# Feed-forward branch in the last group's steps, six banks for the first projections, row tiles of 32 queries of four heads

## The diff under test

The feed-forward branch leaves the part ahead of the first step and is worked off in four rounds of two tiles in the steps of the last group, in the bank of the projections, which is free there. Its products are now made of three float32r matmuls from `xT_hi` and `xT_lo`, so the float32 copy of the transposed x is gone. Each tile's result is added to `acc` on its own:

```diff
+
+GATE_AT = {0: (2, 4), 1: (2, 5), 2: (3, 6), 3: (4, 1), 4: (5, 4), 5: (5, 6), 6: (6, 6), 7: (6, 7)}
+SHIFT_AT = {0: (2, 5), 1: (4, 2), 2: (5, 7), 3: (6, 8)}
+EXPS_AT = {0: (3, 0), 1: (4, 2), 2: (6, 0), 3: (7, 0)}
+SCALE_AT = {0: (3, 0), 1: (4, 2), 2: (6, 0), 3: (7, 1)}
+LOW_AT = {0: (3, 1), 1: (4, 3), 2: (6, 1), 3: (7, 2)}
+LOW_HI_AT = {0: (3, 2), 1: (4, 4), 2: (6, 2), 3: (7, 4)}
+LOW_LO_AT = {0: (3, 2), 1: (4, 4), 2: (6, 1), 3: (7, 3)}
+FFN_AT = {0: (3, 5), 1: (3, 6), 2: (4, 5), 3: (4, 8), 4: (6, 2), 5: (6, 4), 6: (7, 4), 7: (7, 9)}
+ADD_AT = {0: (3, 5), 1: (3, 5), 2: (4, 5), 3: (5, 1), 4: (6, 3), 5: (6, 5), 6: (7, 5), 7: (7, 8)}
...
+            def add_ffn(n):
+                dve.wait_ge(ffn_out, n + 1)
+                if ADD_AT[n] >= (n, n + 3):
+                    dve.wait_ge(acc_added, FFN_GROUP * NT + n + 1)
+                else:
+                    dve.wait_ge(acc_added, (FFN_GROUP - 1) * NT + n + 1)
+                dve.tensor_tensor(acc[:, n, :], proj_ps[:, :], acc[:, n, :], ALU.add).then_inc(ffn_added, 1)
+
```

The gate products and the output products on TensorE:

```diff
+            def gate_in(n):
+
+                b = n % FFN_TILES
+                if n == 0:
+                    pe.wait_ge(aw_split, 1)
+                    pe.wait_ge(cos_done, rope_index(PASSES - 1, PAIR - 1, 1, UNITS - 1) + 1)
+                elif b == 0:
+                    pe.wait_ge(ffn_added, n)
+                tokens = slice(n * P, (n + 1) * P)
+                for k in range(KT):
+                    pe.matmul(gate_ps[:, b, :], xT_hi[:, k, tokens], aw_hi[:, k, :], start=(k == 0), stop=False)
+                    pe.matmul(gate_ps[:, b, :], xT_hi[:, k, tokens], aw_lo[:, k, :], start=False, stop=False)
+                    last = pe.matmul(gate_ps[:, b, :], xT_lo[:, k, tokens], aw_hi[:, k, :],
+                                     start=False, stop=(k == KT - 1))
+                last.then_inc(gated_in, 1)
+
+            def turn_low(r):
+                pe.wait_ge(gate_step, 8 * r + 8)
+                for b in range(FFN_TILES):
+                    last = pe.transpose(proj_ps[:, b * P:(b + 1) * P], low[:, r % 2, b, :], ident[:])
+                last.then_inc(low_turned, 1)
+
+            def ffn(n):
+                r, b = divmod(n, FFN_TILES)
+                if b == 0:
+                    pe.wait_ge(lowT_lo_done, r + 1)
+                    pe.wait_ge(bt_split, 1)
+                else:
+                    pe.wait_ge(ffn_added, n)
+                l_hi, l_lo = lowT_hi[:, r % 2, b, :], lowT_lo[:, r % 2, b, :]
+                pe.matmul(proj_ps[:, :], l_hi, bt_hi, start=True, stop=False)
+                pe.matmul(proj_ps[:, :], l_hi, bt_lo, start=False, stop=False)
+                pe.matmul(proj_ps[:, :], l_lo, bt_hi, start=False, stop=True).then_inc(ffn_out, 1)
```

A row tile was 128 queries of one head; it is now 32 queries of each of the four heads. The score products, the mask, the maximum, the exponential and the normalisation of row tile k reach only to its own last column, and the rest of the probabilities stays zero, set once by GpSimd:

```diff
-def score_parts(i):
-
+def row_start(ls):
+
+    return S - P * (ls % 2 == 0) - (ls % NT + 1) * P
+
+
+def row_width(ls, k):
+
+    return ls % NT * P + (k + 1) * SUB
+
+
+def score_parts(i, k):
 
     half = NT // 2
     if i < half:
-        return [(0, max(2, i + 1))]
-    cut = half - (i == half)
-    return [(0, cut), (cut, i + 1)]
-
-
-def key_blocks(t, gl, first, end):
+        return [(0, row_width(i, k))]
+    if i == half:
+        return [(0, (half - 1) * P), (half - 1, 2 * P)]
+    return [(0, HALF), (half, row_width(i, k) - HALF)]
+
```

```diff
+            def clear(probs, k):
+
+                end = probs.shape[2]
+                pool.memset(probs[:, k, end - P + (k + 1) * SUB:end], 0.0).then_inc(cleared, 1)
+
+            def set_tri():
+                pool.wait_ge(consts_done, 2)
+                for h in range(R):
+                    rows = slice(h * SUB, (h + 1) * SUB)
+                    pool.tensor_copy(tri[rows, :], mask[rows, rows]).then_inc(consts_done, 1)
...
+            set_tri()
+            pool.wait_ge(consts_done, CONSTS)
+            for k in range(R - 1):
+                clear(probs_even, k)
...
             def exp_head(it, ls, h):
                 n = it * (STEPS * R) + ls * R + h
-                w = (ls % NT + 1) * P
+                a, w = row_start(ls), row_width(ls, h)
                 act.wait_ge(max_done, n + 1)
...
-                act.activation(probs_of(ls)[:, h, 0:w], score_ps[h % 2][:, b:b + w], ACT.Exp, bias=neg_max[:, h:h + 1],
+                act.activation(probs_of(ls)[:, h, a:a + w], score_ps[h % 2][:, b:b + w], ACT.Exp, bias=neg_max[:, h:h + 1],
                                accum_out=row_sum[:, h:h + 1]).then_inc(exps, 1)
 
...
             def row_max(it, ls, h):
 
                 n = it * (STEPS * R) + ls * R + h
-                w = (ls % NT + 1) * P
+                w = row_width(ls, h)
                 dve.wait_ge(scored, n + 1)
                 o = score_ps[h % 2][:, score_base(ls % NT):score_base(ls % NT) + w]
-                dve.tensor_tensor(o[:, w - P:w], o[:, w - P:w], mask[:], ALU.add).then_inc(masked, 1)
+                dve.tensor_tensor(o[:, w - SUB:w], o[:, w - SUB:w], tri[:], ALU.add).then_inc(masked, 1)
                 dve.wait_ge(masked, n + 1)
                 dve.tensor_reduce(neg_max[:, h:h + 1], o, AX.X, ALU.max, negate=True).then_inc(max_done, 1)
 
```

```diff
                     pe.wait_ge(exps, n - 1)
-                if i % (NT // 2) == 0:
-
-                    pe.wait_ge(roped, rope_index(it, gl, i // (NT // 2), Q_UNIT + h) + 1)
-                q_hi, q_lo = qT_hi[:, h, i * P:(i + 1) * P], qT_lo[:, h, i * P:(i + 1) * P]
+                if i % (NT // 2) == 0 and h == 0:
+
+                    pe.wait_ge(roped, rope_index(it, gl, i // (NT // 2), Q_UNIT + R - 1) + 1)
+                q_hi, q_lo = (t[:, i * R + h].rearrange("p h s -> p (h s)") for t in (qT_hi, qT_lo))
                 base = score_base(i)
-                for first, last_block in score_parts(i):
-                    m = (last_block - first) * P
+                for first, m in score_parts(i, h):
                     o = score_ps[h % 2][:, base + first * P:base + first * P + m]
-                    k_hi, k_lo = (key_blocks(t, gl, first, last_block) for t in (kT_hi, kT_lo))
+                    k_hi, k_lo = (key_columns(t, gl, first, m) for t in (kT_hi, kT_lo))
                     pe.matmul(o, q_hi, k_hi, start=True, stop=False)
                     pe.matmul(o, q_hi, k_lo, start=False, stop=False)
```

Queries are stored by row tile; `ctx_hi` and `ctx_lo` are put back in the order of heads as they are taken out of PSUM:

```diff
+        qT_hi = sb("qT_hi", [P, S // SUB, R, SUB], F32R)
+        qT_lo = sb("qT_lo", [P, S // SUB, R, SUB], F32R)
         w_hi = sb("w_hi", [P, UNITS, KT, D], F32R)
         w_lo = sb("w_lo", [P, UNITS, KT, D], F32R)
...
-                    act.activation(ctx_hi[:], ctx_ps[:, :], ACT.Copy).then_inc(ctx_hi_done, 1)
+                    act.activation(in_heads(ctx_hi[:, :]), of_row_tiles(ctx_ps[:, :]), ACT.Copy).then_inc(ctx_hi_done, 1)
...
-                    lo_part(ctx_lo[:], ctx_ps[:, :], ctx_hi[:]).then_inc(ctx_lo_done, 1)
+                    lo_part(in_heads(ctx_lo[:, :]), of_row_tiles(ctx_ps[:, :]), in_heads(ctx_hi[:, :])).then_inc(ctx_lo_done, 1)
```

The six projections of the first half are staged in six buffers, loaded without waiting for one another, and written to six banks, in the order k, four q, v. The splits of their weights move from VectorE to ScalarE and GpSimd, the sum of their rotary embedding from GpSimd to VectorE:

```diff
-        ffn_ps = [score_ps[0][:, HID:S], score_ps[1][:, HID:S], ctx_ps[:, :]]
+        first_ps = [proj_ps[:, :], score_ps[0][:, 0:HID], score_ps[1][:, 0:HID], score_ps[0][:, HID:S],
+                    score_ps[1][:, HID:S], ctx_ps[:, :]]
...
-            return ctx_ps if is_ahead(it, gl, c) and unit % 2 == 1 else proj_ps
+            return first_ps[AHEAD.index(unit)] if is_ahead(it, gl, c) else proj_ps
...
 
             load_x(0)
             load_x(1)
-            load_unit(0, 0)
-            load_unit(0, 1)
+            load_first(0)
+            load_first(1)
+            sp.dma_start(cos_sb[:, 0:HALF], cos_t[:, 0:HALF]).then_inc(cos_loaded, 16)
+            sp.dma_start(sin_sb[:, 0:HALF], sin_t[:, 0:HALF]).then_inc(sin_loaded, 16)
             load_x(2)
+            load_first(2)
             load_x(3)
...
+            def split_first(n):
+                pool.wait_ge(w_hi_done, n + 1)
+                pool.tensor_tensor(w_lo[:, AHEAD[n]], first_stage[n].rearrange("p (k d) -> p k d", k=KT),
+                                   w_hi[:, AHEAD[n]].bitcast(F32), ALU.subtract).then_inc(w_split, 1)
...
+            def first_unit_hi(n):
+                act.wait_ge(first_loaded[n], 16)
+                act.activation(w_hi[:, AHEAD[n]], first_stage[n].rearrange("p (k d) -> p k d", k=KT), ACT.Copy)\
+                    .then_inc(w_hi_done, 1)
...
+                dve.wait_ge(cos_done, n + 1)
+                dve.tensor_tensor(straight[:, b], straight[:, b], rot[:, b], ALU.add).then_inc(rope_summed, 1)
...
                 if part == 0:
 
                     if is_ahead(it, gl, c):
-                        if unit == V_UNIT + 2:
-                            pe.wait_ge(v_taken, 1)
-                        elif unit >= 2:
-                            pe.wait_ge(cos_done, max(1, unit - 2))
+                        before = AHEAD.index(unit)
+                        pe.wait_ge(w_split, before + 1)
+                        pe.wait_ge(turn_lo, NT // 2)
```

The order on TensorE ahead of the first step:

```diff
             turn_x(0)
             turn_x(1)
-            gate_in(0)
             turn_x(2)
```

(212 more changed lines are left out.)

412 lines of the change are left out of this document (184 added, 228 removed).

## The computation

```python
xn = layernorm(x)                                   # x: 1024 tokens x 512
q, k, v = xn @ Wq + bq, xn @ Wk + bk, xn @ Wv + bv  # 32 query heads, 8 groups of k and v, D = 128
q, k = rope(q), rope(k)
probs = softmax(causal(q @ k.T / sqrt(D)))          # four query heads share one group's k and v
attn = (probs @ v) @ Wo + bo
gates = 8 * softmax(xn @ Wr.T + br)                 # feed-forward branch: 8 experts of rank 16
ffn = 2 * sum_h(gates[h] * (xn @ A[h].T) @ B[h].T)
out = x + attn + ffn
```

## The kernel as it stood

| | |
|---|---|
| median time | 1057.62 us (1056.23 to 1058.63) |
| profiled execution: time, span | 1057.0 us, 1055.2 us |
| TensorE (PE) busy | 1017.3 us, 96% |
| VectorE (DVE) busy | 638.4 us, 60% |
| ScalarE (ACT) busy | 728.7 us, 69% |
| GpSimd (POOL) busy | 604.0 us, 57% |
| chain that ended last, PE's share | 88% |

### Its profile

The page is one execution under the profiler, slowest core; times in us unless marked ns, Lnnn a source line. Parts: engine busy times, 40 slices in busy tenths (PEclk is TensorE's granted clock), DMA queues, the critical chain, the costliest instruction groups (busy, mean ns, idle before and its releaser), DMA issues.

```text
span 1055.2 us, 14801 instructions
## 1 busy us (share of the span) xinstructions
PE 1017.3 (96%) x5272; PEld 845.7 (80%) x5272; DVE 638.4 (60%) x1334; ACT 728.7 (69%) x1375; POOL 604.0 (57%) x522
## 2 busy tenths in 40 slices
PE   6799999999999999999999999999999999999997
PEld 5668888888888888888888888888888888887875
DVE  7956656565655566565655665656565556656674
ACT  3447777676866777676866776767686777767764
POOL 3879653685548836488346965368454883647000
PEclk9999999999999999999999999999999999999999
DMA  5110100011001100001000110001100110000000
GB/s 191 40 41 21 51 11 1 21 41 30 11 1 31 40 21 11 21 21 52 1 11 21 31 41 11 1 21 41 31 11 1 41 32 20 11 1 21 21 21 21
DMA packets 33658, 28.00 MB, mean 27 GB/s; under 512 B 1840, under 2 KB 26928, under 8 KB 33584
## 3 DMA queue, kind: packets, MB, share of 16 engines
q1 hardware_dynamic: 32336, 25.43, 8.1%
q10 hardware_dynamic: 1248, 1.62, 0.4%
HBM read 24.95 MB, written 2.10 MB: 26 GB/s over the span
## 4 chain that ended last, share of the span: by engine, by line
PE 88%; DVE 4%; ACT 4%; issue 2%; DMA 1%; POOL 1%; ACTq 0%; POOLq 0%
PE turn L1127 11%; PE proj L985 7%; PE proj L987 7%; PE proj L986 7%; PE ctx L1157 6%; PE ctx L1161 6%; PE ctx L1159 6%; PE score L1013 6%; PE ctx L957 6%; PE score L1015 6%; PE score L1014 6%; PE ctx L959 5%; PE ctx L958 5%; ACT ctx_hi L675 1%; ACT rot L554 1%
## 5 line engine op out<-in xcount | busy, mean ns | idle before, releaser
L700 DVE TENSOR_TENSOR pT_lo<-turn,pT_hi 128x512 fp32r<-128x512 f32 x288 | 194.6, 686 | 152.6 <-ACT pT_hi L660 151.8
L660 ACT ACTIVATE pT_hi<-turn 128x512 fp32r<-128x512 f32 x288 | 164.7, 595 | 94.6 <-PE turn L1127 93.7
L722 DVE TENSOR_REDUCE neg_max<-score 128x1 f32<-128x128 f32 (+7 forms) x256 | 194.0, 758 | 8.7
L449 POOL TENSOR_TENSOR straight<-straight,cos_sb 128x512 f32<-128x512 f32 x38 | 48.9, 1287 | 222.7 <-ACT rot L554 222.7
L985 PE MATMUL proj<-xT_hi,w_hi 128*128 128x512 f32 x372 | 149.1, 401 | 3.5 <-DVE xT_lo L700 1.9
L1013 PE MATMUL score<-kT_hi,qT_hi 128*128 128x512 f32 (+2 forms) x384 | 136.6, 356 | 9.8 <-ACT probs_odd L561 7.6
L987 PE MATMUL proj<-xT_hi,w_lo 128*128 128x512 f32 x372 | 145.6, 391 | 0.0
L986 PE MATMUL proj<-xT_lo,w_hi 128*128 128x512 f32 x372 | 145.2, 390 | 0.0
L1015 PE MATMUL score<-kT_hi,qT_lo 128*128 128x512 f32 (+2 forms) x384 | 131.4, 342 | 0.0
L1014 PE MATMUL score<-kT_lo,qT_hi 128*128 128x512 f32 (+2 forms) x384 | 130.8, 341 | 0.0
L1157 PE MATMUL ctx<-pT_hi,v_hi 128*128 128x512 f32 x288 | 129.3, 449 | 1.2 <-DVE pT_lo L700 1.2
(11 more groups left out here) (101 smaller groups left out, 2030.1 us busy)
## 6 DMA issues: line engine op xcount, KB each, us to landing
stage<-wq SPq DMA_DIRECT2D x32, 256.0 KB, 2.8
stage<-wo SPq DMA_DIRECT2D x32, 256.0 KB, 2.6
acc<-x SPq DMA_DIRECT2D x4, 512.0 KB, 6.3
stage<-wk SPq DMA_DIRECT2D x8, 256.0 KB, 2.8
stage<-wv SPq DMA_DIRECT2D x8, 256.0 KB, 2.8
out<-acc SPq DMA_DIRECT2D x8, 256.0 KB, 2.0
cos_sb<-cos_t ACTq DMA_DIRECT2D x1, 512.0 KB, 5.3
sin_sb<-sin_t ACTq DMA_DIRECT2D x1, 512.0 KB, 6.1
```

Source lines behind the costliest of these rows:

```text
L700: return dve.tensor_tensor(out_lo, src_ps, hi.bitcast(F32), ALU.subtract)
L722: dve.tensor_reduce(neg_max[:, h:h + 1], o, AX.X, ALU.max, negate=True).then_inc(max_done, 1)
```

## On the chip

Run time stayed within half a per cent, down by 0.41%.

The changed kernel takes 1052.75 us (median of five runs, 1052.21 to 1053.71); the kernel before, on the same chip, 1057.01 us (1056.23 to 1058.63). The ratio is 0.9959, 95% interval 0.9945 to 0.9974: 4.3 us faster, where 1036 us were forecast. The profiled execution has a span of 1050.4 us, against 1055.2 before.

What follows compares the result with a forecast made beforehand. The prediction took TensorE to bound the kernel and summed 1057.6 - 19 (opening) - 13 (row tiles) + 10 (last group) to about 1036 us, range 1022 to 1062 us.

Steps and rivals of the forecast that it cites:

- the first step: First attention step, which ends the stretch before the groups: predicted to begin at about 48 us instead of 67.
- the opening: Stretch before the first attention step: taking the feed-forward branch out and separate banks for first projections gain 19 us.
- The row tiles: Attention steps of all eight groups: scores shrink by 48 of 128 columns on average at the diagonal, gaining about 13 us.
- The floor for short products: Narrow steps (1st, 2nd, 6th) of each group: short products have a minimum time, so these save less; no separate size.
- the forecast's strongest rival: Scores and gates: products under 256 columns pay four times per column, giving about 1070 us; chance of slower 0.21.
- The last group: Final attention group: the feed-forward branch returns with about 16 us of work, partly filling TensorE's waits, net cost 10 us.

## Review

### Why the prediction was wrong

The prediction was 1036 us, in a range of 1022 to 1062 us; measured were 1052.75 us, 4.3 us below the kernel before instead of 21. The time lay in the range, but the gain was a fifth of the one forecast.

**The main cause of the measured outcome:** the change lets the first step begin 14.0 us earlier, but puts the eight additions of the output bias into GpSimd's queue at the head of the first two steps, 5.0 us each four. TensorE then waits 2.8 us for the split of Wo and 3.8 us for the rotated queries of step 4, and the work behind each wait takes about 1.5 us more, as the clock is at its lower level, 1.2 GHz. At the fourth output projection only 4.8 us of the gain are left; with the additions left out 15 us are. Without them the changed kernel took 1042.3 us instead of 1052.75; the same additions left out of the kernel before, where they stood in the opening, were worth about 2 us. The 4.8 us that are left of the opening's gain are the whole gain of the change in the trace, as the 10.2 us that the groups up to the seventh gained and the last group's loss of 10.3 us cancel.

**The step that failed** was the opening, priced at a gain of 19 us from TensorE's own work, with the first step put at 48 us. Of the 17 us by which the whole gain was missed, 14 lie here: 5 until the first step and 9 in the first four steps.

- The first step came at 52.9 us. The prediction counted 28 us of TensorE work from the first transposes at 7.9 us on, which left 12 us for waits. The trace has 36.3 us of busy time and 8.7 us of idle time, so it was the work that was sized too small. About 4 us of the excess is the lower clock (an estimate from the trace: the twelve products of the first projection took 4.5 us, against 2.9 us in the kernel before, and from 44.65 to 49.79 us, behind a wait of 2.0 us for the last rotated queries, 5.1 us went by on work that takes 2.7 at full clock). For the rest the prediction lists no products to compare with. Its 1.09 us for a tile's gate products is a duration; the next work started 0.92 us after them.
- The waits were expected to go with the branch. They did not: between 7.9 us and the first step TensorE was idle for 8.7 us instead of 9.3. With the branch taken out of the kernel before and nothing else, the first step came at 61.7 us instead of 66.9, and the time fell by some 5 us to 1053.1: TensorE's work went, and its waits for GpSimd's writes of the queries grew from 1.9 to 8.1 us. An engine whose work is removed finds the next queue.
- The sum ended at the first step. It never priced where the bias additions went, though the diff moves them from the opening (five on GpSimd, three on VectorE) into the steps. The gain of 14.0 us at the first step was 11.6 at the first output projection and 4.8 at the fourth.

**The row tiles** were sized right: 13 us forecast, 1.6 us a group; measured 1.57 us a group, over the third to the seventh. The terms under it were partly luck. With the score products alone put back to full width, 0.98 us of the 1.57 went; the other 0.59 us matches a shorter wait for the exponential, which the prediction did not have. The floor for short products was there, though the row that it was read from does not show it (0.60 us is the duration of four transposes, which start 0.09 us apart). Each score is made of three products; at full clock the three take 0.25 us at 32 columns, 0.30 at 160, 0.36 at 256 and 0.69 at 512 (medians over the groups), and the second and the third start 0.11 us apart from 32 to 224 columns. So the forecast's strongest rival, four times the price per column below 256 columns, does not happen. Its time was also added up wrongly: 1036 + 29 + 14 is 1079 us, not 1070. The Trainium skill, page "TensorE: Matmul & The Clock Gate", section "LDWEIGHTS (loading the stationary operand)", has a weight load take its number of columns divided by 1.2, in ns, which is 107 ns for 128 columns. The 0.11 us between the second and the third product agrees with it; no run here changed the weight loads.

**The last group** was forecast to cost 10 us net, 16 us of work with some of it in waits, and cost 10.3: TensorE was busy for 15.6 us more there than in the kernel before and idle for 5.3 us less. The term came out in both parts, though the row tiles' saving of about 1.6 us is inside the 10.3, so what was added to the group is nearer 12 (an estimate). The branch left out of the changed kernel saved only 5.0 us in the group, however: TensorE's idle time there rose from 3.7 to 11.2 us, and twelve output products behind waits of 1.3 and 1.4 us ran at a clock of 0.50, some 2.5 us longer. Why the group's waits without the branch are 2.1 us longer than in the kernel before stays open.

### What to carry to other kernels

When a change frees the engine that bounds a stage, follow the queue of every other engine through that stage and the next before taking the gain: here GpSimd, busy for 57% of the span, had one gap of 2.65 us in the 51 us that counted. Small work moved "into the steps" has to be placed by what stands behind it in that queue: 10 us of additions cost 2 us in one place and 10.5 in another. A wait of TensorE can cost more than its length: behind the waits of 2.8 and 3.8 us the work ran at the lower clock for a while and took about 1.5 us more each time.

### What the runs showed of the hardware

- Short float32r products have a floor and no penalty. Three score products with 128x128 weights take 0.25 us together at 32 columns, 0.28 at 128, 0.30 at 160, 0.36 at 256, 0.53 at 384 and 0.69 at 512; the second and the third start 0.11 us apart from 32 to 224 columns.
- An addition of 128x512 float32 on VectorE with both operands in SBUF took 0.69 us where GpSimd stood idle (`straight<-straight,rot` of the changed kernel's opening, at 27.89, 32.80 and 36.11 us). With the bias additions on VectorE, GpSimd working beside it, four took 5.47 us, 1.37 us each, and the next four 4.00 us, and GpSimd's own operations beside the first four took 1.61 and 1.59 us instead of 1.29. The Trainium skill, page "SBUF — State Buffer", section "Who interferes with whom", states an exclusive lock between the two engines on a shared pair of ports. The lengthened operations on both sides agree with it.
- Behind waits of 2.8 and 3.8 us the granted clock of a stretch was 0.53 and 0.54, mostly the lower level of 1.2 GHz. It fell at the second wait although TensorE had been busy without a gap from 88 to 93 us. Behind a wait of 2.0 us in the opening it was 0.50 from 43 to 49 us. In the last group of the kernel before, six waits of up to 1.4 us left it at 1.00; with the branch left out of the changed kernel it was 0.50 behind two waits of 1.3 and 1.4 us that lay 1 us apart.
